# Reordering VectorE's work in the shift pairs of a two-layer mixing and FFN kernel

### Which function is being tuned?

```python
# x: (32, 64, 1024) float32: 32 samples of 64 channels, 1024 wide
def _L0_cond_ref(x, c, weight, c_weight, bias):      # grouped convolution, 9 taps, 4 groups
    out = lax.conv_general_dilated(x, weight, window_strides=(1,), padding=[(4, 4)],
                                   dimension_numbers=('NCH', 'OIH', 'NCH'), feature_group_count=4)
    return out + jnp.einsum('nd,od->no', c, c_weight)[:, :, None] + bias[None, :, None]

def _L0_ffn_ref(h, W, b, A, B, gate_w, gate_b):      # W 1024x1024, rank-64 addition, gate over 4 ranks
    out = jnp.einsum('bsd,od->bso', h, W) + b
    ...                                              # softmax gate, top 1, low-rank product
    return out + final.reshape(bsz, seq, -1)

def _L1_cond_ref(x, embedding, ...):                 # per-sample 64x64 channel mixture from a small MLP
    out = jnp.einsum('boi,bih->boh', agg_w, x) + agg_b[:, :, None]

def _L1_ffn_ref(x, W_base, b_base, ...):             # W_base 1024x1024, 8 experts of rank 16, sparsemax router
    return base_out + expert_out

x = x + _L0_ffn_ref(_L0_cond_ref(x, ...), ...)
x = x + _L1_ffn_ref(_L1_cond_ref(x, ...), ...)
```

### What does the change do?

On SyncE, in the pairs of `shift_pair`, the four edge transfers `move_z(a, 0)` are issued after the loads of rows 3 and 1 instead of before them. On VectorE, in `shift_pair`, the four `prep_split` steps are no longer together ahead of tile `b`'s first half: two come behind the take of C11 (bank `b_z`), two behind the second half of tile `b`; P5's take moves to the front, the plain remainder of tile 0 comes before S4's split, and the splits of A11 and A12 come later. In pair 7, ScalarE issues the load of slot T1 (behind P5) before it casts the plain weights instead of after, and VectorE makes their low part after P6's take instead of before P5's. No work is added or removed.

```diff
@@ SyncE, shift pairs
                     if shifted(a - 2):
                         stored(0, g - 1)
                         load_x(0, g)
-                    move_z(a, 0)
                     stored(3, g - 1)
                     load_x(3, g)
                     stored(1, g - 1)
                     load_x(1, g)
+                    move_z(a, 0)
@@ ScalarE, pair 7
                     load_slot(T4, P4)
+                    load_slot(T1, P5)
                     split_plain()
-                    load_slot(T1, P5)
                     split_slot(B11)
@@ VectorE, shift_pair
                 take_first(g)
-                for part in (0, 1, 3, 2):
-                    prep_split(part, g)
+                dve.wait_ge(p_done[P5], made(g))
+                take(b_y, 3, g, took_p5)
                 sum_mix(b, 0)
                 dve.wait_ge(c11_done, g + 1)
                 dve.wait_ge(took_p1, made(g))
                 take(b_z, 0, g, fin11, BANK)
-                dve.wait_ge(p_done[P5], made(g))
-                take(b_y, 3, g, took_p5)
-                split_a(A11, g + 1)
+                prep_split(0, g)
+                prep_split(1, g)
                 dve.wait_ge(p_done[P6], made(g))
                 take(b_x, 1, g, took_u2)
-                split_s(S4, g)
-                split_a(A12, g + 1)
-                sum_mix(b, 1)
-                dve.wait_ge(c21_done, g + 1)
-                take(b_w, 2, g, took_w, BANK)
                 dve.wait_ge(fin11, g + 1)
                 dve.wait_ge(took_u2, made(g))
                 take_plain(0, g)
+                split_s(S4, g)
+                sum_mix(b, 1)
+                prep_split(3, g)
+                prep_split(2, g)
+                split_a(A11, g + 1)
+                dve.wait_ge(c21_done, g + 1)
+                take(b_w, 2, g, took_w, BANK)
                 dve.wait_ge(p_done[P7], made(g))
                 dve.wait_ge(took_w, made(g))
                 take(b_x, 2, g, fin21)
+                split_a(A12, g + 1)
                 split_a(A21, g + 1)
                 split_a(A22, g + 1)
@@ VectorE, other pairs
-                if g == PAIRS - 1:
-                    split_plain()
                 dve.wait_ge(p_done[P5], made(g))
                 take(b_y, 3, g, took_p5)
@@
                     take(b_x, 1, g, took_u2)
                 if g == PAIRS - 1:
+                    split_plain()
                     split_slot(B11, 0)
                     split_slot(B11, 1)
```

### What does the profiler show before the change?

The page is one execution under the profiler, slowest core; times in us unless marked ns, Lnnn a source line. Parts: engine busy times, 40 slices in busy tenths (PEclk is TensorE's granted clock), DMA queues, the critical chain, the costliest instruction groups (busy, mean ns, idle before and its releaser), DMA issues.

```text
span 496.6 us, 8338 instructions
## 1 busy us (share of the span) xinstructions
PE 492.9 (99%) x2889; PEld 457.0 (92%) x2889; DVE 356.1 (72%) x781; ACT 141.6 (29%) x298; POOL 159.3 (32%) x134
## 2 busy tenths in 40 slices
PE   9999999999999999999999999999999999999997
PEld 8999999999999999999999988898998989899886
DVE  3966998656787978778789767675667667666654
ACT  4732244322424323252252321211212121121200
POOL 1000020012645434464012762440626235062620
PEclk9999999999999999999999999999999999999999
DMA  8844305428494667855999752522415142250312
GB/s 325 321 140 161 106 1 160 149 96 264 164 310 144 242 206 237 270 163 191 315 417 397 296 200 85 175 99 84 153 65 196 59 139 96 93 183 2 127 44 84
DMA packets 43653, 86.40 MB, mean 174 GB/s; under 512 B 4299, under 2 KB 19259, under 8 KB 43612
## 3 DMA queue, kind: packets, MB, share of 16 engines
q1 hardware_dynamic: 34556, 63.49, 38.4%
q10 hardware_dynamic: 9056, 22.38, 12.1%
HBM read 58.81 MB, written 24.97 MB: 169 GB/s over the span
## 4 chain that ended last, share of the span: by engine, by line
PE 99%; DVE 0%; issue 0%; POOL 0%; POOLq 0%
PE b_p L1728 10%; PE b_x L1745 7%; PE b_x L1748 7%; PE b_x L1747 7%; PE b_p L1729 5%; PE b_m L1676 5%; PE b_y L1748 5%; PE b_y L1745 5%; PE b_y L1747 5%; PE b_m L1704 3%; PE b_z L1747 2%; PE b_z L1748 2%; PE b_z L1745 2%; PE b_w L1748 2%; PE b_w L1745 2%; PE b_w L1747 2%
## 5 line engine op out<-in xcount | busy, mean ns | idle before, releaser
L730 ACT CAST a_hi<-mixed 128x512 fp32r<-128x512 f32 x63 | 37.7, 620 | 141.4 <-DVE mixed L1110 82.0
L655 POOL TENSOR_TENSOR xs<-xs,mixw_sb 128x512 f32<-128x512 f32 x28 | 38.8, 1398 | 116.9 <-DMA xs<-x_scratch 82.2
L1728 PE MATMUL b_p<-wp,a_hi 128*128 128x464 f32 (+1 forms) x224 | 72.6, 377 | 0.0
L1729 PE MATMUL b_p<-wp,a_lo 128*128 128x232 f32 (+1 forms) x224 | 60.1, 268 | 0.0
L1307 DVE TENSOR_TENSOR xs<-b_x,xs 128x464 f32<-128x464 f32 (+2 forms) x52 | 33.4, 643 | 30.0 <-PE b_x L1788 15.6
L1146 DVE TENSOR_TENSOR a_lo<-mixed,a_hi 128x512 fp32r<-128x512 f32 x63 | 51.6, 846 | 4.1 <-ACT a_hi L730 3.8
L741 ACT CAST s_hi<-s_sums 128x512 fp32r<-128x512 f32 x56 | 34.6, 620 | 63.5 <-POOL s_sums L618 35.4
L1154 DVE TENSOR_TENSOR s_lo<-s_sums,s_hi 128x512 fp32r<-128x512 f32 x56 | 43.9, 818 | 8.1 <-POOL s_sums L623 8.1
L1728 PEld LDWEIGHTS b_p<-wp,a_hi 128*128 128x128 f32 x224 | 42.0, 188 | 5.2
L1729 PEld LDWEIGHTS b_p<-wp,a_lo 128*128 128x128 f32 x224 | 42.7, 191 | 0.7
L618 POOL TENSOR_TENSOR s_sums<-mixed 128x512 f32<-128x512 f32 x13 | 16.8, 1295 | 82.1 <-DVE mixed L1107 59.4
(11 more groups left out here) (310 smaller groups left out, 1276.5 us busy)
## 6 DMA issues: line engine op xcount, KB each, us to landing
blk<-x_scratch SPq DMA_DIRECT2D x16, 512.0 KB, 3.9
xs<-in_x SPq DMA_DIRECT2D x30, 256.0 KB, 4.0
x_scratch<-xs SPq DMA_DIRECT2D x30, 256.0 KB, 3.8
xs<-x_scratch SPq DMA_DIRECT2D x28, 256.0 KB, 3.0
out_dram<-xs SPq DMA_DIRECT2D x27, 256.0 KB, 2.4
blk<-in_xblk SPq DMA_DIRECT2D x10, 516.0 KB, 4.1
w_raw<-in_wcat SPq DMA_DIRECT2D x8, 546.0 KB, 8.3
praw<-in_wcat ACTq DMA_DIRECT2D x8, 464.0 KB, 5.5
```

The lines of the kernel that those rows point to most:

```text
L655: pool.tensor_tensor(x_rows, x_rows, bbase[:, a:b], ALU.add).then_inc(x_biased[q], 1)
L730: act.copy(a_hi[:, op, :, :], mixed[:, op, :, :]).then_inc(ahi_done[op], 1)
L1728: pe.matmul(both, x_hi, wp[:, k, :, 0:PLAIN[l]], start=(k == 0), stop=False, skip_group_check=True)
L1729: ins = pe.matmul(dst, x_lo, wp_hi[:, k, 0:PLAIN[l]], start=False, stop=(k == NCH - 1), skip_group_check=True)
```

### What were the times without the change?

| what | value |
| --- | --- |
| time, median of 3 | 498.3 us |
| profiled execution: its time, its span | 498.3 us, 496.6 us |
| TensorE (PE) busy | 492.9 us, 99% of the span |
| VectorE (DVE) busy | 356.1 us, 72% |
| ScalarE (ACT), GpSimd (POOL) busy | 141.6 us, 159.3 us |
| chain of work that ended last | PE 99% |
| `split_a` on VectorE, L1146, 63 times | mean 846 ns |
| granted TensorE clock | full, in all 40 slices |

### What was predicted before the run?

The prediction took TensorE to bound the kernel, with no gap to give back: no gain, about 0.1 us lost in each of four pairs, so 498.3 + 0.4 = 498.7 us, range 497.4 to 501.0 us.

### Did it help?

Run time went up by 1.3%.

The changed kernel takes 504.66 us (median of 6, 504.13 to 506.76), against 498.41 us for the kernel before in the same comparison (6 executions, 497.57 to 498.98): a ratio of 1.013, 95% interval 1.0109 to 1.0149. Its profiled execution took 504.05 us with a span of 502.3 us, 5.7 us longer than the span before.

A forecast was written before the change was run, and what follows sets the result against it.

The forecast's parts named there:

- No gain, since TensorE had no gap: Whole shift pair and pair 7: TensorE is busy throughout at full clock, so the gain on the path is about 0.
- The deadline: Shift pairs: the tightest is VectorE's take of P7, releasing the low-rank matmul into b_x at 143.00, with 1.5 us slack before.
- The size of the miss: Take of P7 in shift pairs: just in time with A11 at 0.85 us; about 0.1 us lost in each of four.
- The upper bound: Take of P7 ends at 143.7, 0.7 us too late, with A11's split at 1.54 us while GpSimd works too.
- Nothing lost in the blocks' splits behind the take: Later splits of A12, A21 and A22 feed a block each of the next pair's plain product, which comes in steps.
- Nothing from pair 7: Pair 7: its changed order on ScalarE and VectorE was expected to cost nothing; VectorE busy 27.30 of 33.00 us.
- Nothing from the edge transfers: SyncE in the shift pairs: the changed order of the edge transfers was expected to cost nothing.
- The strongest other way: Every shift pair: take 0.7 us late, next plain product held another 0.3 us; 4 us slower, about 502.3 us.

### Why was the prediction wrong?

**The main cause.** The reordering moved work of VectorE out of its idle time into a stretch that was already full, and in the shift pairs beside GpSimd, which makes VectorE's splits take up to 2.6 times as long (1.79 against 0.69 us). In each of pairs 3 to 6 this cost 1.18 us (31.19 against 30.01 us between the same marks), 4.7 us in all. In pair 7 the take of P7 cost 1.3 us of wait plus 0.16 us hidden in the record before it, and 0.1 us behind it; 0.2 us came back from a shorter restart earlier in the pair, so it lost 1.4 us net. By TensorE's starts the profiled execution was 0.3 us ahead before its first late take: 4.7 + 1.4 - 0.3 = 5.8 us, against 5.7 us that the span grew. The proof for the larger part: with the order left as changed, but GpSimd's block sums held back until VectorE's take of P7 was done, the kernel took 500.77 us instead of 504.66 us, a shift pair took 30.09 us, and TensorE had no recorded wait in those pairs. For pair 7 it is the kernel with pair 7's changes alone, which has the same wait of 1.3 us.

**No gain, since TensorE had no gap: right but for 0.2 us.** TensorE was busy for the whole of a shift pair and of pair 7 before. Yet in pair 7 two of its starts came 0.1 us late each, which the busy time did not show, and the change closed that gap. It was small beside what was lost.

**The deadline: right.** The prediction had named VectorE's take of P7, which releases the low-rank matmul into b_x. All five new waits are on it, 5.0 us in all.

**The size of the miss: wrong, and this decided the outcome.** The prediction had the take 0.7 us too late as an upper bound, but took A11's split at its mean over the whole kernel, 0.85 us, for the likely case, and so came to 0.1 us lost per pair; 1.18 us were lost. The upper bound was none either. In the shift pair the two weight splits took 2.29 us (2.14 in the sum), A11's split 1.79 us (1.54), the take of b_w with the gap behind it 0.76 us (0.61), and the take of P7 ended at 143.76, against a step at 142.74. The mean was the wrong price: GpSimd begins its sums as soon as VectorE ends the mixing sum of tile b, so it runs just there, in each of the four pairs. With GpSimd quiet the same three splits took 1.19 + 0.69 = 1.88 us instead of 4.08 us, and that difference of 2.2 us is more than the 1.0 us by which the take came too late.

The Trainium skill, "SBUF — State Buffer", section "Who interferes with whom", says that a VectorE instruction with two SBUF inputs contends with a GpSimd instruction that reads SBUF, and that one with at most one SBUF input outside the two-port modes does not. The traces agree: the splits, with both inputs in SBUF, slowed from 0.69 to 1.79 us, while the take of b_w, with one input in PSUM, took 0.68 us both beside GpSimd's sum and without it.

**Nothing lost in the blocks' splits behind the take: so it came, but without room to spare.** When A11's split was moved behind the take of P7, the take came in time, and the next plain product waited at its block borders instead: 504.17 us, and 31.15 us per pair. One more split behind the take was enough to miss a second deadline. In the changed kernel itself TensorE was already about 1.1 us late there, which gave the splits as much more time.

**Nothing from pair 7: wrong.** VectorE's busy share, 27.3 of 33.0 us, was taken as room enough, but it does not say where the idle time lies. Before, the take of P7 ended only 0.26 us before TensorE's step. The split of the plain weights, 2.15 us, had run while VectorE would have been idle; the change put it ahead of that take, and VectorE waited 1.96 us for P5 instead. ScalarE's cast of these weights waited for P5 as well, for 3.33 us; the two engines' edits were not tried one without the other. With the changes of pair 7 alone the kernel took 500.14 us, against 498.27 us before, with one new wait of 1.3 us.

**Nothing from the edge transfers: not contradicted.** With the shift pairs' new order but the transfers as before, a pair took the same 31.19 us. They were not moved alone.

**The strongest other way** was given as 1.0 us lost in each of four pairs, 502.3 us: 0.7 us at the take and 0.3 us in the splits behind it. The 1.18 us that came are close to it, in part by luck: 1.08 us fell at the take, 0.10 us in the slower restart of the matmul behind it, and none in the splits. It should have been the likeliest case, and pair 7 was missing from it.

**What stays open.** The new order of the shift pairs alone lost 6.7 us, 2 us more than its four late takes. And with both causes removed (the block sums held back, and pair 7 as before) the kernel still took 500.14 us, 1.8 us more than before. TensorE's starts place the loss behind pair 6: 0.5 us in both traces at a load by DMA at the end of pair 7, 0.3 us more in pair 7 with the shift pairs' order alone, and 1.2 and 1.4 us in pair 9, where TensorE waits for VectorE's gate. The gate stands behind a low part that waits for GpSimd's sums, and these stand behind a reload of residual rows by DMA. SyncE issues that reload when the store ahead of it has landed, 4.0 us after it issued the store in both traces, against 3.0 us in the kernel before and 2.8 us in the changed kernel, which has no wait there. With pair 7 changed as well, the kernels with the block sums held back and with A11's split moved behind the take wait only 0.4 and 0.5 us. What makes the store land late was not tried.

### What carries over to other kernels?

When TensorE has no gap, moving another engine's work has almost nothing to gain and can lose: list each release that TensorE needs, write down by how much it is met now (here 1.5 us and 0.26 us), and recompute each one at the prices of the engines' real neighbours in that stretch, not at the mean of the kernel. An idle stretch of an in-order engine is worth something where it stands; work taken out of it and put behind the next wait is added to the busy part in full. An engine off the critical path can cause the bottleneck's gaps by running at the wrong moment: here one more wait, on GpSimd, gave back 3.9 us.

### What was not expected of the hardware?

- Beside GpSimd's sums a split of 128x512 with both inputs in SBUF took 1.79 us on VectorE, against 0.69 us with GpSimd quiet, and two weight splits 2.29 against 1.19 us. GpSimd's own sums suffered less: two took 1.57 and 1.74 us, and the one beside A11's split 1.29 us, against 1.29 and 1.30 us in the kernel before at 291 and 294 us, where VectorE waited.
- A recorded wait of 0.92 us on TensorE cost 1.08 us, and gaps of 0.25 us between matmuls had no wait in the profile at all, since a matmul's record lasts longer than the step to the next. A queue that looks gapless by busy time has to be checked by the starts.
